# Second layer of a graph network on one core: the transposed one-hot matrix of odd blocks is made on ScalarE in two operations instead of on VectorE in one

## The chip, the cores and the metric

The kernel runs on one core of a Trainium2 chip. What counts is the device time of one execution in microseconds (us); the kernel before was timed three times, and one further execution was recorded with the hardware profiler. All durations below come from that profiled execution. Engines are named as in the profile: PE is TensorE, DVE is VectorE, ACT is ScalarE, POOL is GpSimd and SP is SyncE.

## The reference, cut to what matters

Two layers of a graph network over 3125 nodes and 50000 edges, the edges sorted by their destination. The first layer is a gated sum of messages; the change does not touch it. The second is attention over the edges that end in a node:

```
Q = (enh @ Wq + bq).reshape(N, H, D)          # H = 4 heads, D = 64
K = (enh @ Wk + bk).reshape(N, H, D)
V = (enh @ Wv + bv).reshape(N, H, D)
rel = rel_w[edge_relations]                    # 64 relations
mod_k = K[src] + 0.2 * rel[:, None, :]
scores = jnp.einsum('ehd,ehd->eh', Q[dst], mod_k) / D ** 0.5
seg_max = jax.ops.segment_max(scores, dst, num_segments=N)
ex = jnp.exp(scores - seg_max[dst])
denom = jax.ops.segment_sum(ex, dst, num_segments=N)
w = ex / denom[dst]
agg = jax.ops.segment_sum(w[:, :, None] * V[src], dst, num_segments=N)
```

`Q[dst]` and `rel[...]` are made by matrix products with a one-hot matrix: one row for each node of a window of 128 nodes (or for each relation), one column for each edge, a one where the edge belongs to the row.

## The kernel before, in words

The second layer cuts the sorted edges into 220 blocks of up to 256 edges, so that each block's destinations lie in one window of 128 nodes. Ten blocks make a batch; twenty (`KEEP`) make one turn of the buffers. Each engine has its own program, a software pipeline: in its step u it runs a list of stages, and a stage with lag l then works on block u - l. The engines meet only in semaphores, and each engine executes its list strictly in order.

What one block b needs, and who does it:

- SP loads the block's row of destinations and relations, spread over 128 partitions, into one of four slots of `block_row` (`load_block_row`, two DMAs). The slot is free again when the one-hot matrix of block b - 4 is done.
- POOL starts two indirect DMAs that gather 256 rows of keys and values (`gather_keys_values`, line L486). The buffers hold twenty blocks, so the gather of block b waits until DVE has weighted the values of block b - 20.
- DVE compares the row with the partition number: `one_hot_t` (L997), 128x512 bfloat16 in, float32r out, the transposed one-hot matrix `hot_t`. There are four buffers of it, which lie in `ht_hi`, `ht_lo` and `hot_more`.
- PE (`keys_and_queries`) transposes the gathered keys, adds the relation by a product with one half of `hot_t`, and then multiplies the window's queries `q_now` with the other half.
- ACT copies the window's queries (`fetch_query`, L699) and brings the keys from PSUM to SBUF (`copy_keys`, L705).
- DVE multiplies keys and queries (`products`, L1004) and adds the two halves (`pair_parts`, L1011); PE sums over each head and collects ten blocks in one PSUM bank.
- Seventeen steps later ACT makes the other one-hot matrix (`node_distances` L711, a Square, and `one_hot1` L718, a Relu), DVE weights the values (`weight_values`, L1075), PE sums them by node (`aggregate`), and DVE adds the sum to `agg` (`add_agg`, L1099).

After the last block e of each batch there is a chain for the segment maxima: ACT copies the scores, DVE runs `local_maxima` (L1020 to L1025) in its step e+3, `running_maxima` (L1036 to L1054) in step e+4 and `segment_maxima` (L1062 to L1068) in step e+5, with a PE product after each of the first two; then ACT takes the exponentials (`exponents`, L732, tile `e_row`), and PE and ACT bring them into columns for `weight_values`.

In what follows "ACT step b" is the step in which ACT runs `fetch_query` for block b and `copy_keys` for block b - 1; `one_hot1` for b - 17 and `node_distances` for b - 16 follow in it, and in step e+5 the `exponents` of the batch that ended with block e stand between `copy_keys` and `one_hot1`. "DVE step b" is the step with `one_hot_t` of block b, `products` of block b - 2, `add_agg` of block b - 19, `pair_parts` of block b - 2, `weight_values` of block b - 17 and, behind these, the maxima. The lists that say so:

```python
pipeline(act, [(fetch_query, 0), (copy_keys, 1), (copy_weights, 6), (exponents, 5), (one_hot1, 17), (node_distances, 16), (copy_scores, 2)],
         BLOCKS, KEEP, straight=True)
pipeline(dve, [(one_hot_t, 0), (products, 2), (rescale, 19), (add_agg, 19), (pair_parts, 2), (weight_values, 17), (local_maxima, 3),
               (running_maxima, 4), (segment_maxima, 5)], BLOCKS, KEEP, straight=True)
```

Of the kernel before, what the change touches and what calls it, by code (L numbers as in the profile page):

```python
# [35 lines left out]
KEEP = 2 * BATCH  # L36
BROWS = 4
# [8 lines left out]
def build(nc, x, src, dst, etype, ea, w1, wg, b_cat, w2, b2, ln0, query_col, wqkv, b_qkv, rel, wo, b_o, ln1, out):  # L46
    f32, i32, f32r, bf16 = mybir.dt.float32, mybir.dt.int32, mybir.dt.float32r, mybir.dt.bfloat16
    ALU, ACT, AX = mybir.AluOpType, mybir.ActivationFunctionType, mybir.AxisListType
# [10 lines left out]
    with ctx:  # L59
        def sem(name):  # L60
            return ctx.enter_context(nc.semaphore(name))

        def sems(name, n):
            return [sem(f"{name}{i}") for i in range(n)]

        def sb(where, name, shape, dt):
            return where.enter_context(nc.sbuf_tensor(name, shape, dt))
# [6 lines left out]
        iota_part = sb(ctx, "iota_part", [P, 1], f32)  # L74
        eps_col = sb(ctx, "eps_col", [P, 1], f32)
        one_col = sb(ctx, "one_col", [P, 1], f32)
# [72 lines left out]
        with l1:  # L149
# [16 lines left out]
            with qt:  # L166
# [8 lines left out]
                with a1:  # L175
# [3 lines left out]
                    block_row = sb(a1, "block_row", [P, BROWS, 2, CHUNK], bf16)  # L179
# [39 lines left out]
        def hot_t(turn):  # L219

            if turn % 4 >= 2:
                return hot_more[:, turn % 2, :, :]
            return (ht_hi if turn % 4 == 0 else ht_lo)[:].rearrange("p q c n -> p (q c n)").rearrange("p (k e) -> p k e", k=2)
# [31 lines left out]
        brow_in, kept_in = sems("brow_in", BROWS), sems("kept_in", BATCH)  # L255
        idx1_done, hot_t_done, key_ready, key_copied, query_fetched, query_ready, prod_done, paired, scores_ready = (
            sem(n) for n in ("idx1_done", "hot_t_done", "key_ready", "key_copied", "query_fetched", "query_ready",
                             "prod_done", "paired", "scores_ready"))
# [15 lines left out]
            sem(n) for n in ("x2_normed", "x2_scaled", "x2_scaled_early", "y_early_done", "y_late_done"))  # L274
        idx_seen, rel_in, rel_done, agg_zero = sem("idx_seen"), sem("rel_in"), sem("rel_done"), sem("agg_zero")
        segments_known, dist1_done = sem("segments_known"), sem("dist1_done")

        def after(engine, signal, n):

            if not isinstance(n, int) or n > 0:  # L280
                engine.wait_ge(signal, n)

        def pipeline(engine, stages, count, body, straight=False):

            rounds = count // body

            def step(k, u):
                for stage, lag in stages:  # L290
                    if isinstance(k, int) and not 0 <= body * k + u - lag < count:
                        continue
                    stage(k + (u - lag) // body, (u - lag) % body)


            peeled = -(-max(lag for _, lag in stages) // body) + 1
            for k in range(peeled):
                for u in range(body):
                    step(k, u)
            if straight:  # L300
                for k in range(peeled, rounds):
                    for u in range(body):
                        step(k, u)
            else:
                with engine.Fori(peeled, rounds) as k:
                    for u in range(body):
                        step(k, u)
            for u in range(max(lag for _, lag in stages)):
                step(rounds, u)
# [19 lines left out]
        def _(sp):  # L329
# [8 lines left out]
            for half in range(2):  # L338
                rows = slice(half * EDGE_DIM, (half + 1) * EDGE_DIM)
# [57 lines left out]
            def load_block_row(k, q):  # L397
                b = KEEP * k + q
                slot = q % BROWS
                after(sp, hot_t_done, b - BROWS + 1)  # L400
                for half in range(2):
                    sp.dma_start(block_row[half * RELS:(half + 1) * RELS, slot, :, :].rearrange("p k e -> p (k e)"),
                                 row_tab[ds(b, 1), half, :].to_broadcast([RELS, 2 * CHUNK])).then_inc(brow_in[slot], 16)
# [19 lines left out]
            for w in range(WINDOWS):  # L423
                q = w % 2
                after(sp, mix_done, w - 1)
                sp.dma_start(v_in[:, q, :], kv_tab[w * P:(w + 1) * P, HID:]).then_inc(v_arrived[q], 16)
            for w in range(WINDOWS):
                rows = min(P, NODES - w * P)
# [152 lines left out]
        def _(act):  # L581
            s = nc.scalar
# [109 lines left out]

            pipeline(act, [(enhance, 1), (normed(h2_done), 0), (high_parts, 3)], WPAD, 2)

            def fetch_query(k, q):
                b = KEEP * k + q
                w = act.value_load(win_i[0:1, ds(b, 1)], min_val=0, max_val=WINDOWS - 1)
                after(act, query_ready, b - 1)
                s.copy(q_now[:, q % 2, :, :].rearrange("p t f -> p (t f)"),  # L699
                       q_tab[:, ds(w, 1), :, :].rearrange("p o t f -> p (o t f)")).then_inc(query_fetched, 1)  # L700
# [35 lines left out]
            def copy_weights(k, q):  # L736
                if q % BATCH == BATCH - 1:
# [4 lines left out]

            node_phase_over(act)
            act.wait_ge(q_lo_done, WINDOWS)
            pipeline(act, [(fetch_query, 0), (copy_keys, 1), (copy_weights, 6), (exponents, 5), (one_hot1, 17), (node_distances, 16), (copy_scores, 2)],
                     BLOCKS, KEEP, straight=True)


# [31 lines left out]
        def _(dve):  # L780
# [209 lines left out]


            def one_hot_t(k, q):
                b = KEEP * k + q
                slot = q % BROWS
                dve.wait_ge(brow_in[slot], 32 * ((KEEP // BROWS) * k + q // BROWS + 1))
                after(dve, query_ready, b - 3)
                v.tensor_scalar(hot_t(q).rearrange("p k e -> p (k e)"), block_row[:, slot, :, :].rearrange("p k e -> p (k e)"),  # L997
                                iota_part[:], None, ALU.is_equal).then_inc(hot_t_done, 1)
# [166 lines left out]
        def _(pe):  # L1165
# [20 lines left out]
            for i in range(2):  # L1186
# [6 lines left out]
                e = i * (CHUNK - 1)  # L1193
# [123 lines left out]
            def keys_and_queries(k, q):  # L1317
                b = KEEP * k + q
                pe.wait_ge(kept_in[q % BATCH], 32 * (2 * k + q // BATCH + 1))
                pe.wait_ge(hot_t_done, b + 1)  # L1320
                after(pe, key_copied, b - 1)
                for c in range(2):
                    to = bank[q % 2][:, c * CHUNK:(c + 1) * CHUNK]
                    for i in range(2):
                        tr(to[:, i * P:(i + 1) * P], kept(q, c * P, P)[:, i, :], i == 0, False)
                    last = mm(to, rel_parts[:, c * P:(c + 1) * P], hot_t(q)[:, 1, :], False, True)
                last.then_inc(key_ready, 1)
                pe.wait_ge(query_fetched, b + 1)
                after(pe, prod_done, b - 1)
                for c in range(2):  # L1330
                    to = bank[2 + q % 2][:, c * CHUNK:(c + 1) * CHUNK]
                    for t in range(2):
                        last = mm(to, q_now[:, q % 2, t, c * P:(c + 1) * P], hot_t(q)[:, 0, :], t == 0, t == 1)
                last.then_inc(query_ready, 1)
# [35 lines left out]
            def aggregate(k, q):  # L1370
# [4 lines left out]
                for i in range(2):  # L1375
# [5 lines left out]
                     BLOCKS, KEEP, straight=True)  # L1381
# [3 lines left out]
            for w in range(WINDOWS + 2):  # L1385
                if w < WINDOWS:
                    q = w % 2
# [5 lines left out]
                if w >= 2:  # L1393
                    q = w % 2
# [59 lines left out]
```

## Time and profile before

| | |
|---|---|
| time, median of 3 runs | 1718.26 us (1716.55 to 1720.41) |
| time of the profiled execution | 1715.36 us |
| its span in the profile | 1713.6 us |
| busy: PE, DVE, ACT, POOL | 1501.5, 1509.0, 1190.4, 1027.2 us |
| instructions: PE, DVE, ACT, POOL | 10591, 3365, 2820, 1052 |
| start of the second layer's blocks | about 950 us (first gather at 950.8) |
| exponentials of the first and the last batch | 995.4 and 1604.9 us |

The span runs from the first to the last instruction; the execution's own time is 1.8 us longer. Busy time is the time in which an engine executes something; two instructions of one engine overlap by a tenth of a microsecond or so, so that the start of one to the start of the next is what an instruction costs its engine when nothing is waited for. A number in brackets at the end of a row of the timeline is the idle time before it and what ended it.

### The profile page before, as it was taken

How to read it: one execution, taken by the hardware profiler on the slowest of the kernel's cores; microseconds unless marked ns; L12 is line 12 of the kernel's file. 1: busy time of each engine (PE TensorE's matmuls, PEld its weight loads, DVE VectorE, ACT ScalarE, POOL GpSimd, SP SyncE). 2: the span in 40 equal slices, each digit the busy share in tenths (PEclk: the TensorE clock that was granted, in tenths of full speed). 3: DMA queues.
4: the chain of work that ended last, by engine and by line, in shares of the span. 5: the costliest groups of instructions: out<-in, count | busy, mean ns of one | idle time of the engine just before them, and what ended most of it. 6: DMA issues, size and time to landing. Idle time of an engine off the chain costs nothing. (4 is left out here: it accounts for less than half of the span.)

```text
span 1713.6 us, 40351 instructions
## 1 busy us (share of the span) xinstructions
PE 1501.5 (88%) x10591; PEld 1368.2 (80%) x10591; DVE 1509.0 (88%) x3365; ACT 1190.4 (69%) x2820; POOL 1027.2 (60%) x1052
## 2 busy tenths in 40 slices
PE   6879999999999999999549589899999999989744
PEld 3669999999999999998338478787887877777533
DVE  4559999999999999998778499999999999999777
ACT  1458888888888888886246367676777777777514
POOL 0446665666656665663270677777777777777074
PEclk9989999999999999999869899999999999999867
DMA  4356666666666666663022977777777777777423
GB/s 134 136 186 186 187 186 186 186 188 186 187 186 187 186 187 180 192 186 102 29 111 112 297 237 233 224 230 228 229 229 230 230 228 228 229 227 222 183 61 103
DMA packets 158122, 319.42 MB, mean 186 GB/s; under 512 B 29479, under 2 KB 96776, under 8 KB 157412
## 3 DMA queue, kind: packets, MB, share of 16 engines
q0 software_dynamic: 66560, 219.06, 43.8%
q1 hardware_dynamic: 91364, 98.01, 18.2%
q8 instruction: 88, 1.44, 0.3%
q14 instruction: 110, 0.90, 0.2%
HBM read 291.90 MB, written 25.06 MB: 185 GB/s over the span
## 5 line engine op out<-in xcount | busy, mean ns | idle before, releaser
L473 POOL DMA_INDIRECT gath<-edge_in_tab,idx x392 | 413.5, 1055 | 270.6 <-DVE gate_in L896 207.8
L1167 PE MATMUL bank<-weighted,hot 128*128 128x260 f32 x880 | 238.3, 395 | 32.0 <-ACT hot L718 30.3
L486 POOL DMA_INDIRECT kept_more<-kv_tab,idx x176 | 193.0, 1096 | 60.8 <-issue 37.8
L1167 PE MATMUL bank<-w_lo,relu_hi 128*128 128x256 f32 x784 | 221.8, 283 | 0.0
L1167 PE MATMUL bank<-w_hi,relu_lo 128*128 128x256 f32 x784 | 221.6, 283 | 0.0
L1167 PE MATMUL bank<-w_hi,relu_hi 128*128 128x256 f32 x784 | 221.1, 282 | 0.0
L1167 PEld LDWEIGHTS bank<-weighted,hot 128*128 128x128 f32 x880 | 153.3, 193 | 54.3 <-ACT hot L718 38.7
L625 ACT ACTIVATE relu_hi<-bank 128x512 fp32r<-128x512 f32 x196 | 117.6, 600 | 81.9 <-PE bank L1167 81.8
L486 POOL DMA_INDIRECT xs<-kv_tab,idx x132 | 141.5, 1072 | 49.4 <-issue 23.4
L486 POOL DMA_INDIRECT hs<-kv_tab,idx x132 | 146.8, 1112 | 40.2 <-issue 34.7
L1170 PE MATMUL bank<-ident,gath 128*128 128x128 f32 x784 | 150.2, 273 | 10.6 <-DMA gath<-edge_in_tab,idx 10.6
L1167 PEld LDWEIGHTS bank<-w_hi,relu_lo 128*128 128x128 f32 x784 | 150.4, 192 | 0.0
L711 ACT ACTIVATE dist<-iota_node,rel_col 128x128 f32<-128x128 f32 x440 | 150.1, 390 | 0.0
L1167 PEld LDWEIGHTS bank<-w_lo,relu_hi 128*128 128x128 f32 x784 | 148.9, 190 | 0.0
L1167 PEld LDWEIGHTS bank<-w_hi,relu_hi 128*128 128x128 f32 x784 | 148.9, 190 | 0.0
L699 ACT CAST q_now<-q_tab 128x512 fp32r x220 | 134.0, 609 | 14.2 <-issue 13.1
L1167 PE MATMUL bank<-ea_parts,w_edge_hi 128*128 128x256 f32 x392 | 143.4, 366 | 0.0
L915 DVE TENSOR_TENSOR msg_lo<-msg,msg_hi 128x512 fp32r<-128x512 f32 x196 | 135.7, 693 | 7.8 <-ACT msg_hi L636 1.8
L889 DVE SCALAR_TENSOR_TENSOR relu_lo<-bank,relu_hi 128x512 fp32r<-128x512 f32 x196 | 133.5, 681 | 6.8 <-ACT relu_hi L625 6.8
L905 DVE TENSOR_TENSOR msg<-bank,gate 128x512 f32<-128x512 f32 x196 | 134.2, 685 | 3.5 <-ACT gate L630 2.8
L636 ACT CAST msg_hi<-msg 128x512 fp32r x196 | 121.5, 620 | 20.3 <-DVE msg L905 1.8
L896 DVE TENSOR_TENSOR gate_in<-bank,gath 128x512 f32<-128x512 f32 x196 | 133.4, 680 | 0.0
(275 smaller groups left out, 4904.8 us busy)
## 6 DMA issues: line engine op xcount, KB each, us to landing
block_row<-row_tab SPq DMA_DIRECT2D x440, 64.0 KB
ea_in<-in_ea SPq DMA_DIRECT2D x392, 64.0 KB
kv_tab<-qkv_row SPq DMA_DIRECT2D x26, 258.0 KB, 2.3
edge_in_tab<-node_row SPq DMA_DIRECT2D x26, 256.0 KB, 2.0
gath<-edge_in_tab,idx POOLq DMA_INDIRECT x392
xs<-in_x SPq DMA_DIRECT2D x1, 3328.0 KB, 13.2
rows_tab<-xs SPq DMA_DIRECT2D x1, 3328.0 KB, 9.3
rows_tab<-hs SPq DMA_DIRECT2D x1, 3328.0 KB, 10.9
```

The source lines that it names most:

```text
L473: g.indirect_dma_start(gath[:, q, i, :], None, edge_in_tab, bass.IndirectOffsetOnAxis(ap=idx[:, half, q, i:i + 1], axis=0)).then_inc(gath_ ...
L486: g.indirect_dma_start(kept(u, 0, KVW)[:, i, :], None, kv_tab, bass.IndirectOffsetOnAxis(ap=idx1[:, half, u % BATCH, i:i + 1], axis=0)).th ...
L625: s.activation(relu_hi[:, c % 2, :], bank[c % 2][:], ACT.Relu).then_inc(relu_hi_done, 1)
L636: s.copy(msg_hi[:, b % 2, :, :].rearrange("p i f -> p (i f)"), msg[:, ds(m, 1), :].rearrange("p o f -> p (o f)")).then_inc(msg_hi_done, 1)
L699: s.copy(q_now[:, q % 2, :, :].rearrange("p t f -> p (t f)"), q_tab[:, ds(w, 1), :, :].rearrange("p o t f -> p (o t f)")).then_inc(query_f ...
L711: last = s.activation(dist1[:, q % 2, i, :], iota_node[:], ACT.Square, bias=rel_col[:, ds(b, 1), i], scale=-1.0)
L889: v.scalar_tensor_tensor(relu_lo[:, c % 2, :], in0=bank[c % 2][:], scalar=0.0, in1=relu_hi[:, c % 2, :], op0=ALU.max, op1=ALU.subtract).th ...
L896: v.tensor_tensor(gate_in[:, c % 2, :].rearrange("p (i f) -> p i f", i=2), bank[2 + c % 2][:].rearrange("p (i f) -> p i f", i=2), gath[:, ...
L905: v.tensor_tensor(msg[:, c % MSGS, :], bank[4 + c % 2][:], gate[:, c % 2, :], ALU.mult).then_inc(msg_done, 1)
L915: v.tensor_tensor(msg_lo[:, b % 2, :, :].rearrange("p i f -> p (i f)"), msg[:, ds(m, 1), :].rearrange("p o f -> p (o f)"), msg_hi[:, b % 2 ...
L1167: return nc.tensor.matmul(out_, lhsT=lhs, rhs=rhs, start=start, stop=stop)
L1170: return nc.tensor.matmul(out_, lhsT=in_, rhs=ident[:], is_transpose=True, start=start, stop=stop)
```

## The change

For odd blocks `one_hot_t` returns without doing anything, and ACT makes the matrix instead: `odd_squares` computes (row - partition number) squared into `hot_t`, and `odd_one_hot_t` turns this in place into Relu(1 - x), which is 1 where the difference is zero and 0 elsewhere. Both run over 128x512 elements with a bias that is read from a column in SBUF. They stand at the head of ACT's list, with lags 0 and 1, and all of ACT's other lags grow by 2, so that every ACT step now begins with one of the two: the Relu of block b + 1 in an even step b, the Square of block b + 2 in an odd one. Two new semaphores tell PE and SP of the odd blocks; `hot_t_done` now counts the even ones.

```diff
@@ load_block_row (SP)
-                after(sp, hot_t_done, b - BROWS + 1)
+                if q % 2:
+                    after(sp, odd_hot_done, (KEEP // 2) * k + q // 2 - BROWS // 2 + 1)
+                else:
+                    after(sp, hot_t_done, (KEEP // 2) * k + q // 2 - BROWS // 2 + 1)
@@ scalar
+            def odd_squares(k, q):
+                if q % 2 == 0:
+                    return
+                b, slot = KEEP * k + q, q % BROWS
+                act.wait_ge(brow_in[slot], 32 * ((KEEP // BROWS) * k + q // BROWS + 1))
+                after(act, query_ready, b - 3)
+                s.activation(hot_t(q).rearrange("p k e -> p (k e)"), block_row[:, slot, :, :].rearrange("p k e -> p (k e)"),
+                             ACT.Square, bias=iota_part[:], scale=-1.0).then_inc(odd_squared, 1)
+
+            def odd_one_hot_t(k, q):
+                if q % 2 == 0:
+                    return
+                t = (KEEP // 2) * k + q // 2 + 1
+                act.wait_ge(odd_squared, t)
+                rows = hot_t(q).rearrange("p k e -> p (k e)")
+                s.activation(rows, rows, ACT.Relu, bias=one_col[:], scale=-1.0).then_inc(odd_hot_done, 1)
...
-            pipeline(act, [(fetch_query, 0), (copy_keys, 1), (copy_weights, 6), (exponents, 5), (one_hot1, 17), (node_distances, 16), (copy_scores, 2)],
+            pipeline(act, [(odd_one_hot_t, 1), (odd_squares, 0), (fetch_query, 2), (copy_keys, 3), (copy_weights, 8), (exponents, 7), (one_hot1, 19),
+                           (node_distances, 18), (copy_scores, 4)],
                      BLOCKS, KEEP, straight=True)
@@ one_hot_t (DVE)
+                if q % 2:
+                    return
@@ keys_and_queries (PE)
-                pe.wait_ge(hot_t_done, b + 1)
+                if q % 2:
+                    pe.wait_ge(odd_hot_done, (KEEP // 2) * k + q // 2 + 1)
+                else:
+                    pe.wait_ge(hot_t_done, (KEEP // 2) * k + q // 2 + 1)
```

ACT's program in its steps e+5 (from the exponentials on) and e+6, before the change; `hot` and `dist` are `hot1` and `dist1`, `bank` is PSUM, TENSOR_LOAD and ISA rows read the window's number:

```order
L732 ACTIVATE e_row<-ln_sb 40x256
L734 ACTIVATE factor<-bank 128x4
L718 ACTIVATE hot<-dist,one_col 128x256
L711 ACTIVATE dist<-iota_node,rel_col 128x128 x2
L697 TENSOR_LOAD win_i
L697 ISA x2
L699 ISA
L699 COPY q_now<-q_tab 128x512
L705 COPY hs<-bank 128x2x256
L741 COPY weight_col<-bank 128x80
L718 ACTIVATE hot<-dist,one_col 128x256
L711 ACTIVATE dist<-iota_node,rel_col 128x128 x2
```

The same two steps after the change, and the first row of step e+7:

```order
L753 ACTIVATE e_row<-ln_sb 40x256
L755 ACTIVATE factor<-bank 128x4
L739 ACTIVATE hot<-dist,one_col 128x256
L732 ACTIVATE dist<-iota_node,rel_col 128x128 x2
L705 ACTIVATE hot_more<-block_row,iota_part 128x512
L718 TENSOR_LOAD win_i
...
L720 COPY q_now<-q_tab 128x512
L726 COPY kept_more<-bank 128x2x256
L762 COPY weight_col<-bank 128x80
L739 ACTIVATE hot<-dist,one_col 128x256
L732 ACTIVATE dist<-iota_node,rel_col 128x128 x2
L714 ACTIVATE hot_more<-hot_more,one_col 128x512
```

A Square over `block_row` now stands ahead of the query copy of step e+6, and a Relu over the same tile ahead of step e+7; nothing else in the two steps has moved.

DVE's program at the end of step e+3 and the beginning of step e+4, an odd one, before the change:

```order
L1021 SCALAR_TENSOR_TENSOR ln_sb<-steps_in,s_row 40x256
L1025 TENSOR_SCALAR row_ends<-turn_of,ln_sb 40x10 x2
L997 TENSOR_SCALAR hot_more<-block_row,iota_part 128x512
L1004 TENSOR_TENSOR kept_more<-bank,kept_more 128x2x256
L1092 TENSOR_LOAD win_i
```

The same place after the change, in a batch whose keys lie in `xs`:

```order
L1045 SCALAR_TENSOR_TENSOR ln_sb<-steps_in,s_row 40x256
L1049 TENSOR_SCALAR row_ends<-turn_of,ln_sb 40x10 x2
L1028 TENSOR_TENSOR xs<-bank,xs 128x2x256
```

The comparison between the maxima and the products is gone; the rest stands as it stood.

## Rows read from the trace of the kernel before

**Rows 1.** Busy us of PE, PEld, DVE, ACT, POOL (instructions); clock, DMA share, GB/s

```profile
1023.75:1579.48 555.73, 507.99 (x3231) 441.62 (x3230) 539.90 (x1312) 409.18 (x1026) 425.37 (x400) 1.00 0.78 228
```

**Rows 2.** ACT's exponentials: all 22 (ns min/median/max, starts), and three in the timeline

```profile
L732 ACT ACTIVATE e_row<-ln_sb x22: 416/417/419, 995.4 to 1604.9; 40x256 f32<-40x256 f32 x22
...
1023.75 0.42 ACT L732 ACTIVATE e_row<-ln_sb 40x256 f32<-40x256 f32 x1 [3.30 <-DVE ln_sb L1068]
...
1316.08 0.42 ACT L732 ACTIVATE e_row<-ln_sb 40x256 f32<-40x256 f32 x1 [4.36 <-DVE ln_sb L1068]
...
1579.48 0.42 ACT L732 ACTIVATE e_row<-ln_sb 40x256 f32<-40x256 f32 x1 [3.68 <-DVE ln_sb L1068]
```

**Rows 3.** Waits between 1023.75 and 1579.48: total us, times, longest us

```profile
ACT e_row L732 <- DVE ln_sb L1068: 69.8, 19, 4.4
...
POOL xs L486 <- DVE weighted L1075: 10.3, 23, 1.4
...
POOL kept_more L486 <- DVE weighted L1075: 6.1, 15, 1.8
```

**Rows 4.** ACT in order of time after the exponentials of one batch

```profile
1286.46 0.42 ACT L732 ACTIVATE e_row<-ln_sb 40x256 f32<-40x256 f32 x1 [3.54 <-DVE ln_sb L1068]
...
1287.82 0.61 ACT L699 CAST q_now<-q_tab 128x512 fp32r x1
...
1289.22 0.23 ACT L741 COPY weight_col<-bank 128x80 f32<-128x80 f32 x1 [0.31 <-PE bank L1170]
1289.34 0.51 ACT L718 ACTIVATE hot<-dist,one_col 128x256 f32<-128x256 f32 x1
1289.75 0.68 ACT L711 ACTIVATE dist<-iota_node,rel_col 128x128 f32<-128x128 f32 x2
1290.33 0.61 ACT L699 CAST q_now<-q_tab 128x512 fp32r x1
1290.84 0.58 ACT L705 COPY hs<-bank 128x512 f32<-128x512 f32 x1
...
1292.32 0.61 ACT L699 CAST q_now<-q_tab 128x512 fp32r x1
```

**Rows 5.** DVE in order of time, steps e+3 and e+4 of the next batch

```profile
1304.15 0.69 DVE L1004 TENSOR_TENSOR kept_more<-bank,kept_more 128x512 f32<-128x512 f32 x1 [0.31 <-ACT kept_more L705]
...
1307.84 0.47 DVE L997 TENSOR_SCALAR hot_more<-block_row,iota_part 128x512 fp32r<-128x512 bf16 x1
1308.24 0.67 DVE L1004 TENSOR_TENSOR kept_more<-bank,kept_more 128x512 f32<-128x512 f32 x1
```

**Rows 6.** Two of ACT's groups by form, whole execution (busy us, mean ns)

```profile
L718 ACT ACTIVATE hot<-dist,one_col 128x256 f32<-128x256 f32 x220 | 112.1, 510 | 2.8 <-PE bank L1167 2.3
L732 ACT ACTIVATE e_row<-ln_sb 40x256 f32<-40x256 f32 x22 | 9.2, 417 | 81.8 <-DVE ln_sb L1068 81.8
```

**Rows 7.** PE in order of time, from one aggregation to the next

```profile
1290.17 1.04 PE L1167 MATMUL bank<-weighted,hot 128*128 128x260 f32 x4
...
1292.63 0.60 PE L1167 MATMUL bank<-weighted,hot 128*128 128x260 f32 x2
```

**Rows 8.** Waits for `block_row` (us, times), and DVE's comparisons of blocks 0 and 4

```profile
DMA block_row<-row_tab: 15.3, 7
...
960.63 0.49 DVE L997 TENSOR_SCALAR ht_hi<-block_row,iota_part 128x512 fp32r<-128x512 bf16 x1 [10.46 <-DMA block_row<-row_tab]
...
968.23 0.49 DVE L997 TENSOR_SCALAR ht_hi<-block_row,iota_part 128x512 fp32r<-128x512 bf16 x1 [0.53 <-DMA block_row<-row_tab]
```

**Rows 9.** Two of POOL's gathers and the DVE comparisons that ran beside them (timeline)

```profile
1288.50 1.42 POOL L486 DMA_INDIRECT hs<-kv_tab,idx  x1 [0.30 <-issue]
...
1298.77 0.95 POOL L486 DMA_INDIRECT kept_more<-kv_tab,idx  x1 [0.30 <-issue]
...
1288.62 0.47 DVE L997 TENSOR_SCALAR ht_hi<-block_row,iota_part 128x512 fp32r<-128x512 bf16 x1
...
1298.81 0.48 DVE L997 TENSOR_SCALAR ht_hi<-block_row,iota_part 128x512 fp32r<-128x512 bf16 x1
```

More of the change, by code:

```diff
@@ L276, in build @@
         segments_known, dist1_done = sem("segments_known"), sem("dist1_done")
+        odd_squared, odd_hot_done = sem("odd_squared"), sem("odd_hot_done")
         def after(engine, signal, n):
```

## The prediction, made before the changed kernel had run

> **What bounds the kernel now.** Read first the busy time of the engines over the nineteen whole batches in the middle of the second layer [rows 1], from the exponentials at 1023.75 to those at 1579.48 [rows 2]: 555.73 us, so 29.25 us for a batch of ten blocks. DVE is busy for 539.90 of it, 97%; PE for 507.99, 91%; POOL for 425.37 and ACT for 409.18, 77% and 74%. By these shares alone DVE is the bound and ACT has a quarter of its time to give away.
>
> The waits [rows 3] correct this twice. POOL hardly waits for anybody: its gathers were held by `weight_values` 38 times for 16.4 us in all. 0.30 us stands ahead of every gather, also where no other engine is waited for [rows 9], so the real waiting is about 16.4 - 38 x 0.30 = 5 us, 0.26 us a batch. POOL alone would then need 29.25 - 0.26 = 29.0 us. And ACT's free time is not spread out: 69.8 us of it, 3.7 us a batch, is one wait, for the exponentials' input, at the end of the chain of the maxima. In that wait ACT can't do other work, since it takes its list in order. So the third thing to read is the order of events in one period, from one batch's exponentials to the next: ACT at its beginning [rows 4] and DVE at its end [rows 5].
>
> **What the change removes.** From DVE five comparisons a batch. One costs 1308.24 - 1307.84 = 0.40 us from its start to the next [rows 5], so 2.0 us a batch: DVE's own work falls from 539.90 / 19 = 28.4 to 26.4 us. PE's work does not change; SP's loads keep their number.
>
> **What it adds.** On ACT ten operations of 128x512 a batch, one at the head of each step. The trace has no such operation with a bias column in SBUF. The copy of the queries has the same shape and no bias: 1290.84 - 1290.33 = 0.51 us to the next start [rows 4]. The bias: over 256 columns an operation with a bias column takes 510 ns and one without 417 ns [rows 6], so 0.09 us. I take x = 0.51 + 0.09 = 0.60 us. From below, 0.51, if the bias costs nothing. From above: 128 columns with a bias cost 0.29 us ((1290.33 - 1289.75) / 2), 256 cost 1289.75 - 1289.34 = 0.41 [rows 4], so 512 by the same slope 0.65.
>
> The Trainium skill speaks against the move (page "ScalarE: Activation LUTs", section Rules for kernel authors): operations such as relu or add belong on VectorE, not on ScalarE. The trace agrees for this matrix: 0.40 us on DVE against 2 x 0.60 on ACT by the estimate above. By that rule alone a batch would lose 10 x 0.60 - 5 x 0.40 = 4.0 us of engine time, and by the busy shares alone it would gain; neither is the price, which the loop below sets.
>
> **Where it lies.** ACT's step without the new operation takes 1292.32 - 1290.33 = 1.99 us when nothing is waited for; with it 2.59. PE's step takes 1292.63 - 1290.17 = 2.46 us [rows 7]. So in the steps between two chains ACT becomes the slowest, and DVE has to wait: `products` of block b - 2 needs `copy_keys`, which stands in ACT step b - 1. This closes a loop. The period T of a batch is at least, with e the last block of the batch and T counted from its exponentials:
>
> - rest of ACT step e+5 (exponentials, factor, `one_hot1`, distances): 1287.82 - 1286.46 = 1.36 us [rows 4];
> - ACT step e+6: 1.99 + x, and 1289.34 - 1289.22 = 0.12 for the weights' copy;
> - ACT steps e+7 to e+11: 5 (1.99 + x);
> - ACT step e+12 up to the end of `copy_keys` of block e+11: x + 0.51 + 0.58, and 0.03 until DVE starts;
> - DVE from `products` of block e+11, in its step e+13, through the three maxima of the next batch to the next exponentials: 1316.08 - 1304.15 = 11.93 us [rows 2, 5]. In that sample too DVE had just waited for ACT's keys. The comparison of the odd step e+14 leaves it: 11.93 - 0.40 = 11.53. Those of e+13 and e+15 stay.
>
> The sum is 14.54 + 7x + 11.53 = 26.07 + 7x. With x = 0.60 it is 30.27 us, with 0.51 29.64 and with 0.65 30.62. Before, x was 0 and this loop took 26.07 + 0.40 = 26.5 us, hidden under the 29.25 that DVE and POOL need. The saving on DVE lands almost wholly in steps in which DVE now waits for ACT; during the chain ACT waits for DVE. The two take turns, each with work enough for most of the period. The point from which this decides is x = (29.25 - 26.07) / 7 = 0.45 us, below the least bound.
>
> The period grows by 30.27 - 29.25 = 1.02 us, over nineteen periods 19.4 us. The first period (995.4 to 1023.75, 28.35 us [rows 2]) has no `one_hot1` yet in ACT's steps e+6 and e+7 and no distances in the first: 30.27 less 0.41, 0.41 and 0.58 [rows 4], +0.5. In the last (1579.48 to 1604.9, 25.4 us) the blocks run out, ACT's steps are short, and DVE's three saved comparisons count: -1.
>
> **The added waits.** The Square waits for the block's row, and behind it stand `fetch_query` and `copy_keys` of earlier blocks, for which PE and DVE wait. At the start rows come late: the slot of block 0 was free at 960.63 + 0.49, and its next user, block 4, started at 968.23 [rows 8], so a load takes 7.1 us from the free slot to the data. Odd slots are now freed by the Relu, an ACT operation and a step later than by DVE. I estimate 2 to 4 us until the first batch is through, and take 3. Later a row has from the Relu of block b - 4 (in ACT step b - 5, done about 0.75 into it) to the Square of block b (head of step b - 2): 3 x 2.59 - 0.75 = 7.0 us, just enough. SP's loads of even rows stand between the odd ones in one queue and are freed by DVE as before. The Square's other wait, for the queries of block b - 4, asks for less than `fetch_query` in the same step asks already. PE finds the odd matrix a step earlier than it needs it.
>
> The removed comparisons might also help POOL: a gather took 1.42 us where a comparison began 0.12 us into it, and 0.95 where one began 0.04 us into it [rows 9]. The Trainium skill (page "SBUF — State Buffer", section Who interferes with whom) says that VectorE and GpSimd share a port pair, which a `tensor_scalar` in a 2-port mode holds for its whole length. The trace is of two minds, as these two gathers show. By the rule at its fullest each comparison that goes would free 1.42 - 0.95 = 0.47 us, POOL would need 29.0 - 5 x 0.47 = 26.6 us, and the loop would stand at 30.27 as without it.
>
> Sum, against the profiled execution's 1715.36 us: 19.4 + 0.5 - 1 + 3 = 21.9, so 1737.3. The median of the three runs is 2.9 us above that execution, so **1740 us** in the median. By the bounds of x alone: 1728 (19 x 0.39 + 2) and 1747 (19 x 1.37 + 2.5), each with the 2.9.
>
> **The rivals.** *Faster: ACT's idle time takes the work after all.* For it: DVE's 97% against ACT's 74%. ACT's work grows by 6.0 us, to 409.18 / 19 + 6.0 = 27.5 us, still under 29.25. If the maxima do not hold ACT as I read it, POOL is next at 29.0 us: 19 x 0.25 = 5 us less, 1713; with gathers a little shorter, 1709. Two of the 17 chances below are for gathers that free themselves wholly from the comparisons (1.42 to 0.95 us each time): then ACT's 27.5 us is next, 19 x 1.75 = 33 us less, 1685; the page named above gives the reason. Against the rival: ACT's long wait is there in every batch [rows 3]. The Trainium skill (page "Perfetto Trace Analysis", section Optimizing Scalar/DVE Operations) advises this move when DVE is saturated; this trace shows DVE saturated, and shows also that the chain leaves ACT idle at one place only. 17 in 100.
>
> *Rows arrive late in every period.* If a load takes 8 us rather than 7 (more than 4 x 2.46 - 0.47 = 9.4 is excluded: DVE takes a row four steps after the last use of its slot, and its seven waits for rows, 15.3 us, are those of the start [rows 8]), the row of e+12 comes 1 us too late, ACT stands still in front of its Square, and the period takes another 1 us: 19 us more, 1759. It decides from 7.0 us on. 12 in 100.
>
> *No difference.* The operations overlap more than the trace's other ones and cost 0.48 us or less from start to start, and the start of the blocks costs nothing: 26.07 + 7 x 0.48 = 29.43, so up to 19 x 0.18 = 3.4 us more, 1718 to 1722. 11 in 100.
>
> **Chances and range.** The loop at its price has the remaining 60 in 100, between 1724 and 1750. To hold 8 in 10 the range takes in the low bound and part of the late rows: 1712 to 1753. A measurement can tell about 0.2%, 3.4 us. Faster by more than that 0.17, within it 0.11, slower 0.72.
>
> **What would show it.** Between exponentials 30.3 us instead of 29.25. DVE with fresh idle time, some 30.3 - 26.4 = 3.9 us a batch, ended by ACT's key copies, in the steps between the chains; ACT still waiting some 3 us a batch for the exponentials' input, but hardly for PE's keys; POOL waiting longer for `weight_values`. The new operations with 0.7 us of their own and 0.60 from start to start. Wrong would be: DVE waiting for nothing, ACT's wait for the maxima gone, or ACT waiting for `block_row` beyond the first batch.

## The result, and the profile after

The changed kernel took 1742.5 us in the median of six runs (1739.72 to 1743.79), the kernel before in the same comparison 1718.0 us (six runs, 1716.22 to 1720.41). The ratio is 1.0142 with a 95% interval from 1.0129 to 1.0155: slower by 24.5 us. The profiled execution took 1743.62 us, its span is 1741.9 us, 28.3 us more than the span before.

The busy time of the engines over the same nineteen whole batches as in [rows 1]; the columns are the same.

```profile
1026.84:1605.49 578.65, 523.40 (x3230) 441.89 (x3230) 517.08 (x1217) 510.02 (x1216) 388.77 (x399) 1.00 0.75 219
```

The stretch has grown from 555.73 to 578.65 us: 30.46 us a batch instead of 29.25, 1.21 more. ACT's busy time rose by 100.8 us, DVE's fell by 22.8, and now no engine is busy for more than 91% of the stretch (PE 90, DVE 89, ACT 88). That every engine has about a tenth of its time free, and the program is slower all the same, points to an order of events rather than to one full engine. The exponentials of the changed kernel, as in [rows 2]:

```profile
L753 ACT ACTIVATE e_row<-ln_sb x22: 416/417/418, 998.7 to 1632.6; 40x256 f32<-40x256 f32 x22
...
1300.77 0.42 ACT L753 ACTIVATE e_row<-ln_sb 40x256 f32<-40x256 f32 x1 [3.66 <-DVE ln_sb L1092]
...
1331.21 0.42 ACT L753 ACTIVATE e_row<-ln_sb 40x256 f32<-40x256 f32 x1 [3.61 <-DVE ln_sb L1092]
```

The nineteen periods lie between 30.36 and 30.73 us, almost without scatter. The waits in this stretch (total us, times, longest), as in [rows 3]:

```profile
ACT e_row L753 <- DVE ln_sb L1092: 66.9, 19, 3.7
...
ACT ht_lo L705 <- DMA block_row<-row_tab: 0.3, 1, 0.3
...
DVE kept_more L1028 <- ACT kept_more L726: 17.1, 30, 0.9
DVE hs L1028 <- ACT hs L726: 15.7, 27, 0.9
...
POOL xs L490 <- DVE weighted L1099: 20.2, 19, 1.8
...
POOL hs L490 <- DVE weighted L1099: 15.0, 10, 1.8
...
POOL kept_more L490 <- DVE weighted L1099: 4.7, 12, 1.3
```

ACT waits for almost nothing but the exponentials' input, 3.5 us a batch; between two of these waits it works nearly without a gap. DVE waits 57 times, 32.8 us in all, for ACT's key copies. POOL's gathers wait 39.9 us for `weighted` now; before it was 17.0 us, the 16.4 of [rows 3] and 0.6 more ahead of `hs`, which the prediction had left out. One period in order of time shows how these fit together; ACT and DVE in the timeline of the changed kernel:

```profile
1302.13 0.71 ACT L705 ACTIVATE ht_lo<-block_row,iota_part 128x512 fp32r<-128x512 bf16 x1
1302.74 0.60 ACT L720 CAST q_now<-q_tab 128x512 fp32r x1
...
1304.84 0.71 ACT L714 ACTIVATE ht_lo<-ht_lo,one_col 128x512 fp32r<-128x512 f32 x1
1305.46 0.61 ACT L720 CAST q_now<-q_tab 128x512 fp32r x1
...
1318.94 0.59 ACT L726 COPY kept_more<-bank 128x512 f32<-128x512 f32 x1
...
1303.86 0.69 DVE L1028 TENSOR_TENSOR hs<-bank,hs 128x512 f32<-128x512 f32 x1 [0.85 <-ACT hs L726]
...
1311.78 0.69 DVE L1028 TENSOR_TENSOR hs<-bank,hs 128x512 f32<-128x512 f32 x1 [0.40 <-ACT hs L726]
...
1319.57 0.69 DVE L1028 TENSOR_TENSOR kept_more<-bank,kept_more 128x512 f32<-128x512 f32 x1
```

The Square costs ACT 1302.74 - 1302.13 = 0.61 us to the next start, the Relu 1305.46 - 1304.84 = 0.62. ACT's part of the loop goes from the exponentials at 1300.77 to the key copy of its step e+12, which ends at 1318.94 + 0.59 = 1319.53, and DVE's `products` at 1319.57: 18.80 us. DVE then needs 1331.21 - 1319.57 = 11.64 us through the three maxima to the next exponentials. 18.80 + 11.64 = 30.44 us is this period by the way it is cut. What the rows add is that neither half holds a wait: ACT has no gap from 1300.77 to 1319.53, DVE takes the keys up 0.04 us later, and from there to the exponentials no row of DVE names one. The two halves lie one behind the other and fill the period. The meeting at 1319.57 is close: DVE's last wait for keys that the profile names is the one at 1311.78, so it came to this `products` only just in time itself.

### The profile page after: what moved, and what is told of

The parts are those of the page before. It is cut to its first block and busy times, and to the rows that moved or that the text cites. A ratio compares the mean times of both kernels' runs of the same rounds, so it can differ in the third digit from the quotient of the medians.

```text
span 1741.9 us, 40516 instructions
## 1 busy us (share of the span) xinstructions
PE 1519.7 (87%) x10591; PEld 1369.6 (79%) x10591; DVE 1480.2 (85%) x3255; ACT 1306.4 (75%) x3040; POOL 987.7 (57%) x1052
## 5 line engine op out<-in xcount | busy, mean ns | idle before, releaser
L490 POOL DMA_INDIRECT kept_more<-kv_tab,idx x176 | 174.0, 989 | 72.7 <-issue 38.1
L490 POOL DMA_INDIRECT hs<-kv_tab,idx x132 | 135.0, 1023 | 72.2 <-issue 30.3
L490 POOL DMA_INDIRECT xs<-kv_tab,idx x132 | 134.3, 1018 | 70.6 <-issue 22.5
```

The costliest lines, as they stand in the source:

```text
L490: g.indirect_dma_start(kept(u, 0, KVW)[:, i, :], None, kv_tab, bass.IndirectOffsetOnAxis(ap=idx1[:, half, u % BATCH, i:i + 1], axis=0)).th ...
```

## The experiments

All ratios are to the kernel before, timed beside them on the same chip: 1721.08 us for the first four, 1719.63 us for the last three. A period is the mean over the nineteen between the second and the twenty-first exponentials, as above, unless said otherwise.

### The removal alone

DVE leaves the odd comparisons out, but for those of blocks 1 and 3, and nobody makes them; PE uses the old matrices. SP and PE wait for counts that fit this, which are not shown here.

```diff
@@ one_hot_t (DVE), from the kernel before
+                if q % 2 and b >= BROWS:
+                    return
```

> DVE leaves out the comparisons of odd blocks from block 5 on and nobody makes them instead (PE multiplies with the stale matrices of blocks 1 and 3, so the second layer's numbers are wrong). Loop theory (ACT's steps between two chains and DVE's chain take turns): ACT's step stays at 1.99 us, its loop needs 26.1 us, DVE's own work falls from 28.4 to 26.4 us a batch, so the period falls from 29.25 to between 27.3 and 28.2 us and the kernel to between 1677 and 1698 us. Rival, POOL is the next bound at 29.0 us: period 29.0, 1713 us.

Measured: 1708.75 us, ratio 0.9927 (0.9907 to 0.9947); the period is (1571.74 - 1024.09) / 19 = 28.82 us. Both expectations missed: the saving of 2.0 us of DVE's work is worth 0.43 us, not 1.0 to 2.0, and POOL did not hold the period at 29.0 either. The stretch of this kernel, with the columns of [rows 1]:

```profile
1024.09:1571.74 547.65, 504.75 (x3230) 444.67 (x3230) 510.00 (x1217) 408.77 (x1026) 397.89 (x400) 1.00 0.80 232
```

PE's waits in this stretch say who holds it:

```profile
PE bank L1172 <- ACT hot L721: 26.9, 19, 1.7
PE bank L1175 <- DMA kept_more<-kv_tab,idx: 8.5, 14, 1.3
PE bank L1175 <- DMA xs<-kv_tab,idx: 6.4, 13, 1.1
PE bank L1175 <- DMA hs<-kv_tab,idx: 0.3, 1, 0.3
```

And PE's waits in the kernel before, between 1023.75 and 1579.48:

```profile
PE bank L1167 <- ACT hot L718: 26.7, 19, 1.7
PE bank L1170 <- DMA xs<-kv_tab,idx: 9.0, 17, 1.3
PE bank L1170 <- DMA kept_more<-kv_tab,idx: 8.0, 12, 1.9
PE bank L1170 <- DMA hs<-kv_tab,idx: 2.0, 5, 0.7
PE bank L1167 <- DVE shrink L1054: 0.5, 2, 0.3
```

But for 0.5 us before, PE waits in neither kernel for DVE or for ACT's key copies; what lies between its work is the first aggregation behind each exponentials (1.4 us a batch, the same in both) and gathered rows that come late (19.0 us before, 15.2 now). So PE, though less busy than DVE, sets the pace here, and by the same rows it was a bound of the kernel before, beside DVE. This is a reading of waits: no run shortened PE's work, and PE's busy time is no fixed price, since the same matmuls took 504.75 us here and 523.40 in the changed kernel. Of the 8.1 us by which the stretch became shorter 3.2 us are PE's busy time, 3.8 us late rows and 0.5 us the wait for `shrink`; DVE's freed time became idle (547.65 - 510.00 = 37.7 us, before 15.8). The DMA engines moved 232 GB/s in this stretch and 228 before, so they were not at the limit of their rate in the kernel before.

### The addition alone

ACT makes the odd matrices as in the changed kernel, and DVE then makes them again, so that nothing is taken from DVE. SP, as in the kernel before, waits for DVE's comparison of every block (not shown).

```diff
@@ one_hot_t (DVE), from the changed kernel
                 if q % 2:
-                    return
+                    dve.wait_ge(odd_hot_done, (KEEP // 2) * k + q // 2 + 1)
@@ keys_and_queries (PE)
-                if q % 2:
-                    pe.wait_ge(odd_hot_done, (KEEP // 2) * k + q // 2 + 1)
-                else:
-                    pe.wait_ge(hot_t_done, (KEEP // 2) * k + q // 2 + 1)
+                pe.wait_ge(hot_t_done, b + 1)
```

> ACT makes the matrices of odd blocks, and DVE makes them again into the same buffers, as before the change. Loop theory: seven operations of 0.615 us on ACT's part of the loop, and the comparison of step e+14 back in DVE's part: 30.44 + 0.40 = 30.85 us, up to 31.25 where that of step e+12 counts too; 1750 to 1759 us. The saving on DVE would then be worth 0.4 to 0.8 us of its 2.0 us a batch in the changed kernel. Rival, the busy shares set the time: the saving of 2.0 us a batch is lost in full, 32.4 us, 1784 us.

Measured: 1752.98 us, ratio 1.0184 (1.0163 to 1.0204). The second and the twenty-first exponentials:

```profile
1029.11 0.42 ACT L750 ACTIVATE e_row<-ln_sb 40x256 f32<-40x256 f32 x1 [3.94 <-DVE ln_sb L1089]
...
1614.28 0.42 ACT L750 ACTIVATE e_row<-ln_sb 40x256 f32<-40x256 f32 x1 [3.87 <-DVE ln_sb L1089]
```

(1614.28 - 1029.11) / 19 = 30.80 us, as expected. With the kernel before, the removal and the change this makes a square of four periods: 29.25 us with nothing, 28.82 with the removal alone, 30.80 with the addition alone, 30.46 with both. The addition costs 1.55 to 1.64 us a batch whether or not the removal is there; the removal gives back 0.43 without it and 0.34 with it, of 2.0 us of work. The comparison of step e+14, the only one of the five that stands in DVE's part of the loop, was given 0.40 us by the prediction; that the 0.34 comes near it is in part chance. Over the nineteen periods DVE's part takes 11.84 us on average in the addition alone and 11.64 in the changed kernel, 0.20 less; the other 0.15 lies ahead of it, where DVE takes up the keys 0.20 us after the copy in the one and 0.06 in the other.

### A second Square

The same Square is done twice, the second behind the first by a semaphore, so that ACT has five more operations a batch.

```diff
@@ odd_squares (ACT), from the changed kernel
-                s.activation(hot_t(q).rearrange("p k e -> p (k e)"), block_row[:, slot, :, :].rearrange("p k e -> p (k e)"),
-                             ACT.Square, bias=iota_part[:], scale=-1.0).then_inc(odd_squared, 1)
+                for again in range(2):
+                    if again:
+                        act.wait_ge(odd_squared, 2 * ((KEEP // 2) * k + q // 2) + 1)
+                    s.activation(hot_t(q).rearrange("p k e -> p (k e)"), block_row[:, slot, :, :].rearrange("p k e -> p (k e)"),
+                                 ACT.Square, bias=iota_part[:], scale=-1.0).then_inc(odd_squared, 1)
```

> The Square of each odd block runs twice, the second behind the first, with the same result. Loop theory: four of the five added operations of a batch (those of ACT steps e+6, e+8, e+10 and e+12) lie on the loop, at 0.62 to 0.75 us each with the wait between them: period 30.44 + 2.5 to 3.0 = 32.9 to 33.4 us, 1790 to 1801 us. Rival, ACT is full: all five count, 33.5 to 34.2 us, 1802 to 1816 us. Rival, late rows hold ACT up: the added time hides in the waiting for rows, under 31.5 us, under 1763 us.

Measured: 1814.28 us, ratio 1.054 (1.0518 to 1.0562). That is inside the rival's range, where ACT would be full. The trace decides against it all the same; one period of it:

```profile
1303.12 0.42 ACT L756 ACTIVATE e_row<-ln_sb 40x256 f32<-40x256 f32 x1 [2.77 <-DVE ln_sb L1095]
...
1304.48 1.47 ACT L708 ACTIVATE hot_more<-block_row,iota_part 128x512 fp32r<-128x512 bf16 x2
1305.85 0.62 ACT L723 CAST q_now<-q_tab 128x512 fp32r x1
...
1324.42 0.57 ACT L729 COPY xs<-bank 128x512 f32<-128x512 f32 x1
...
1336.77 0.42 ACT L756 ACTIVATE e_row<-ln_sb 40x256 f32<-40x256 f32 x1 [2.94 <-DVE ln_sb L1095]
...
1325.03 0.69 DVE L1031 TENSOR_TENSOR xs<-bank,xs 128x512 f32<-128x512 f32 x1 [0.77 <-ACT xs L729]
```

ACT still stands idle for 2.8 to 2.9 us before each exponentials, so it is not full. The loop is there with both halves: 1325.03 - 1303.12 = 21.91 us on ACT, and 1336.77 - 1325.03 = 11.74 on DVE, 33.65 in all; the mean of the nineteen periods is 33.79. What I had wrong is the price of the added operation: two Squares took 1305.85 - 1304.48 = 1.37 us to the next start, so the second one 1.37 - 0.61 = 0.76, more than the expectation had counted with. Four of the five stand in ACT's part, and 18.80 + 4 x 0.76 = 21.84. Five would have made 18.80 + 5 x 0.76 = 22.60. The mechanism holds, and the time fell to the rival by the size of x. Most of the 0.15 us more is the wait between the two Squares: in all 95 pairs the second starts 0.74 to 0.75 us after the first, 0.03 us after its end, where an operation that has nothing to wait for starts 0.61 us after a Square, about 0.1 ahead of its end. Of the mean, some 0.1 us on ACT's half and 0.16 on DVE's (11.80 us on average against 11.64) stay unexplained.

### The same two operations, behind the key copies

```diff
@@ scalar's list, from the changed kernel
-            pipeline(act, [(odd_one_hot_t, 1), (odd_squares, 0), (fetch_query, 2), (copy_keys, 3), (copy_weights, 8), ...
+            pipeline(act, [(fetch_query, 2), (copy_keys, 3), (odd_one_hot_t, 1), (odd_squares, 0), (copy_weights, 8), ...
```

> The Square and the Relu stand behind copy_keys in ACT's step and no longer ahead of fetch_query; same operations, same number. Loop theory: the operation of step e+12 falls behind the key copy for which DVE waits, so six instead of seven lie on the loop: period 30.44 - 0.62 = 29.8 us, 1729 to 1732 us. Rival, ACT's total work or the busy shares set the time: nothing changes, 30.4 us, 1742 us.

Measured: 1729.15 us, ratio 1.0046 (1.0029 to 1.0062). The second and the twenty-first exponentials:

```profile
1024.61 0.42 ACT L753 ACTIVATE e_row<-ln_sb 40x256 f32<-40x256 f32 x1 [2.81 <-DVE ln_sb L1092]
...
1592.52 0.42 ACT L753 ACTIVATE e_row<-ln_sb 40x256 f32<-40x256 f32 x1 [2.97 <-DVE ln_sb L1092]
```

(1592.52 - 1024.61) / 19 = 29.89 us. ACT's busy time, its operations and DVE's are those of the changed kernel; only the place within a step differs, and one operation of seven falls out of the path: 30.46 - 29.89 = 0.57, about one x. It is ACT's part that became shorter, from 18.76 us between the exponentials and the end of the key copy to 18.16, on average over the nineteen periods. That is nearly half of the 1.21 us which the change cost.

### Four blocks of ten, in the chain or between the chains

Here ACT makes the matrices of four blocks of each batch instead of five, in two places. A helper `made` tells SP and PE which semaphore and count stands for a block; the two kernels differ in one line. In the first, the operations lie on ACT in the steps e+2 to e+6, around the maxima; in the second in the steps e+7 to e+11, between the chains.

```diff
@@ blocks made by ACT, first kernel
+        on_act = [q for q in range(KEEP) if q % BATCH in (3, 4, 5, 6)]
@@ blocks made by ACT, second kernel
+        on_act = [q for q in range(KEEP) if q % BATCH in (8, 9, 0, 1)]
@@ odd_squares, odd_one_hot_t (ACT)
-                if q % 2 == 0:
+                if q not in on_act:
                     return
@@ one_hot_t (DVE)
-                if q % 2:
+                if q in on_act:
                     return
```

> ACT makes the matrices of four blocks of each ten, odd or even: those at places 3 to 6 of a batch (counted from 0), that is blocks e+14 to e+17 after the batch that ended with e. Their eight operations stand in ACT steps e+12 to e+16, mostly in the time in which ACT waits for the maxima; DVE makes the other six. Loop theory: on ACT's part of the loop lie two operations instead of seven, so it needs about 27 us; the two comparisons of DVE steps e+14 and e+15 leave DVE's part of the chain, 0.4 us more than the removal run, whose period was 28.82; period 28.4 us, 1699 to 1706 us. Rival, POOL is the bound at 29.0: 1713. Rival, the sums of the engines' work set the time: the same as the next kernel.

> The same, but the four blocks are those at places 8, 9, 0 and 1, that is e+9 to e+12: as many operations on ACT and as few on DVE as in the kernel before this one, but all eight stand in ACT steps e+7 to e+11, between two chains. Loop theory: eight operations of 0.615 us on ACT's part instead of seven, and the comparison of step e+14 back in DVE's part: 30.44 + 0.62 + 0.40 = 31.45 us, 1760 to 1766 us. Rival, the sums set the time: no difference to the four in the chain.

Measured: 1718.2 us in the chain, ratio 0.999 (0.9973 to 1.0006); 1776.54 us between the chains, ratio 1.0314 (1.0282 to 1.0347). The same operations on the same engines, and 58 us apart. That decides between a loop and sums of work, since sums are equal. Both sizes missed. Of the second kernel, one period:

```profile
1283.67 0.42 ACT L759 ACTIVATE e_row<-ln_sb 40x256 f32<-40x256 f32 x1 [4.44 <-DVE ln_sb L1098]
...
1300.89 0.59 ACT L732 COPY xs<-bank 128x512 f32<-128x512 f32 x1
...
1302.87 0.59 ACT L732 COPY xs<-bank 128x512 f32<-128x512 f32 x1
...
1315.70 0.42 ACT L759 ACTIVATE e_row<-ln_sb 40x256 f32<-40x256 f32 x1 [4.45 <-DVE ln_sb L1098]
...
1301.51 0.69 DVE L1034 TENSOR_TENSOR xs<-bank,xs 128x512 f32<-128x512 f32 x1 [0.41 <-ACT xs L732]
...
1304.02 0.68 DVE L1034 TENSOR_TENSOR xs<-bank,xs 128x512 f32<-128x512 f32 x1
```

The period is 32.03 us in most cases (mean 32.10). DVE's end of it, 1315.70 - 1304.02 = 11.68 us from `products` of step e+13, is that of the changed kernel. But the key copy for these products ended at 1302.87 + 0.59 = 1303.46, and DVE took it up 0.56 us later: it had got the keys of the step before only at 1301.51, and its own step takes 2.51 us where ACT's step, now without an added operation, takes 1302.87 - 1300.89 = 1.98. So the path leaves ACT one step earlier than I had counted.

The first kernel should have come to a period of 28.4 us and has (1579.98 - 1025.83) / 19 = 29.17; PE's waits in that stretch:

```profile
PE bank L1197 <- ACT hot L745: 21.0, 19, 1.6
PE bank L1200 <- DMA xs<-kv_tab,idx: 12.2, 19, 1.6
PE bank L1200 <- DMA kept_more<-kv_tab,idx: 10.5, 18, 1.3
```

This is PE's picture of the kernel before again, and the two entries move against each other: behind the exponentials PE waits 5.7 us less than before, for gathered rows 3.7 us more.

### Two blocks of ten, in the chain

```diff
@@ blocks made by ACT
-        on_act = [q for q in range(KEEP) if q % BATCH in (3, 4, 5, 6)]
+        on_act = [q for q in range(KEEP) if q % BATCH in (3, 4)]
```

> Only the blocks at places 3 and 4 (e+14 and e+15) on ACT, the two whose comparisons stand in DVE's part of the chain. Loop theory: one operation on ACT's part, the same two comparisons gone from the chain: the same 28.4 us as with four, 1699 to 1706 us, although DVE keeps 0.8 us a batch more. Rival, DVE's total work is what is left: 29.25 less 0.8, against 29.25 less 1.6 with four, so 0.8 us a batch or 16 us slower than with four.

Measured: 1716.73 us in the median of ten runs (1712.61 to 1719.31), ratio 0.9974 (0.9957 to 0.999). It is faster than the kernel before by 0.26%, close to what can be told apart, and about 1.7% faster than the changed one by the two ratios (0.9974 / 1.0142 = 0.983). The expected 28.4 us were missed here too, and the nineteen periods of its profile do not show the gain, since theirs were 29.25 us before: the mean period is (1578.90 - 1022.18) / 19 = 29.30 us, with single periods from 28.41 to 30.86 and one of 33.26. That four blocks or two make no difference of note is what the loop theory expected, and it speaks against DVE's total work, by which two blocks were to be 16 us slower than four. It agrees with the first experiment too: two comparisons more or fewer on DVE are hardly seen as long as PE sets the pace. PE waits 20.1 us behind the exponentials here and 25.2 us for gathered rows, again 6.6 us less than before and 6.2 us more. Why the rows come later in these two kernels is open: their gathers take less of POOL's time than before (416.86 and 417.90 us busy against 425.37), so the length of the gathers alone does not tell it, and the DMA engines moved 229 and 228 GB/s, as before.

## Why the prediction came out as it did

**The loop.** It is what sets the time. Predicted were 30.27 us a period, 14.54 + 7x on ACT and 11.53 on DVE; measured are 30.46, and in one period 18.80 and 11.64. The difference of 0.19 lies on both halves: ACT's took 18.80 us instead of 18.74, since x is 0.61 to 0.62 instead of 0.60, and DVE's is 0.11 longer. That ACT and DVE take turns was shown from three sides: the addition alone carries the cost; the same operations in another place of a step give one x back; and eight operations between the chains cost 58 us more than eight in the chain.

**The sum.** The terms of the prediction, against the two profiled executions:

| | predicted | measured |
|---|---|---|
| up to the first exponentials | +3 | +3.3 (998.7 against 995.4) |
| first period | +0.5 | -0.2 (28.14 against 28.35) |
| nineteen periods | +19.4 | +22.9 (578.65 against 555.73) |
| last period | -1 | +1.6 (27.06 against 25.45) |
| behind the last exponentials | 0 | +0.7 |
| sum | +21.9 | +28.3 |

The medians lie 24.5 us apart, less than the two profiled executions, since that of before was 2.6 us below its median in this comparison and that of after 1.1 above. The 1740 us came from 1715.36 + 21.9 and 2.9 for the median, and 1742.5 was measured. That it came so near is in part luck: the sum was 6.4 us short, 3.5 of it in the nineteen periods and 2.6 in the last, and 4.0 of it were made up for by the 2.9 for the median, since the changed kernel's profiled execution lay 1.1 us above its median and not 2.9 below.

**The first period** was mis-sized. In it the prediction took away the one-hot matrices of two steps and the distances of one, but the rest of step e+5 holds neither of them either:

```profile
999.08 0.71 ACT L705 ACTIVATE ht_lo<-block_row,iota_part 128x512 fp32r<-128x512 bf16 x1
```

The first Square starts 0.4 us after the first exponentials at 998.7, where the sum had 1.36. With that the +0.5 becomes -0.5; -0.2 was measured.

**The last period** is the step that failed: its sign was wrong. I had taken ACT's steps to be short in it, as the blocks run out. ACT and DVE in the last period:

```profile
1614.75 0.72 ACT L714 ACTIVATE hot_more<-hot_more,one_col 128x512 fp32r<-128x512 f32 x1
...
1616.49 0.69 DVE L1028 TENSOR_TENSOR hs<-bank,hs 128x512 f32<-128x512 f32 x1 [0.40 <-ACT hs L726]
...
1618.17 0.42 DVE L1123 TENSOR_TENSOR agg<-agg,bank 128x260 f32 x1 [0.42 <-DVE agg L1112]
```

Four added operations still lie between 1605.49 and 1615.47, DVE waits for key copies until 1616.49, and from the `agg` at 1618.17 the time to the last exponentials is 14.38 us, before 14.39. So the beginning of that period pays as every other does, and the end saves nothing, since the chain there has the same length in both kernels. The three saved comparisons that I had counted (of blocks 215, 217 and 219) lie in steps in which DVE waits for keys, or just ahead of one.

**DVE's idle time.** I expected 3.9 us a batch; it is (578.65 - 517.08) / 19 = 3.24, of which 1.73 are named waits for key copies. DVE's busy time fell by 1.2 us a batch, from 28.4 to 27.2, and not by 2.0. The comparisons did go: the durations of DVE's instructions, added up one by one, fell from 626.8 to 584.9 us, 2.2 a batch. What fell beside them is the time in which two neighbours overlap, which counts once as busy, as an instruction that has to wait starts only after the end of the one ahead of it. The sign and the place are as predicted, and the amount does not enter the sum.

**What bounded the kernel before.** Here the first part of the prediction was wrong, without effect on the time. It read DVE's 97% and POOL's 29.0 us as the next bounds. The removal alone came to 28.82 us, under POOL's supposed bound, and with DVE idle for 37.7 us of the stretch: PE, with its waits behind the exponentials and for late rows, held it. As said there, that is read from PE's waits and not shown by a run. The saving on DVE was therefore worth little in either kernel, 0.34 to 0.43 us of 2.0. The Trainium skill (page "Perfetto Trace Analysis", section Optimizing Scalar/DVE Operations) says that giving work to ScalarE may make sense when VectorE is saturated. The trace does not bear it out here: VectorE at 97% gave work away and the time rose by 1.4%; with two blocks in the chain the same move gained 0.26% in the median and nothing in the nineteen periods of its profile.

**The rivals.** *Faster, ACT's idle time takes the work:* ACT's wait for the exponentials is 66.9 us, before 69.8 [rows 3]; that time stayed where it was and took nothing. *Rows late in every period:* ACT waited for `block_row` once in the nineteen batches, 0.3 us, so the slots' rhythm does not count; nearly all waits for rows lie at the start, as in [rows 8], where the first exponentials came 3.3 us later:

```profile
DMA block_row<-row_tab: 36.6, 9
```

This is the total of the whole execution, with the number of waits. *No difference:* x would have had to be 0.48 or less, and it was 0.61.

## What to carry to other kernels

Before moving work to an engine with free time, ask where in the order of events that time lies: an engine that works through its list in order and waits at one point has nothing to give away between two such points, and a share of busy time does not show that. What is saved on the fullest engine counts only in the steps in which others wait for it, which here left 0.34 to 0.43 us of 2.0. The list of what the *other* engines wait for gives a hint beforehand: PE waited for DVE 0.5 us in nineteen batches, and ACT's long wait for DVE was for the maxima, not for the comparisons. The same operations cost 3% or nothing here by the step in which they stand, so the place is the first thing to try.

## What was unexpected of the hardware

**Gathers are stretched by some VectorE instructions and not by others.** The prediction had suspected the comparisons [rows 9]. Two gathers of the kernel before, and what DVE ran at their start:

```profile
1302.69 1.57 POOL L486 DMA_INDIRECT kept_more<-kv_tab,idx  x1 [0.30 <-issue]
1304.56 0.95 POOL L486 DMA_INDIRECT kept_more<-kv_tab,idx  x1 [0.30 <-issue]
...
1302.41 0.42 DVE L1011 TENSOR_TENSOR hs<-hs 128x256 f32<-128x256 f32 x1
1302.75 0.69 DVE L1075 TENSOR_TENSOR weighted<-kept_more,weight_col 128x520 f32<-128x520 f32 x1
...
1304.15 0.69 DVE L1004 TENSOR_TENSOR kept_more<-bank,kept_more 128x512 f32<-128x512 f32 x1 [0.31 <-ACT kept_more L705]
```

Over the nineteen batches of the kernel before, the 119 gathers that began while DVE ran `products` or `add_agg` (L1004 and L1099, one input in PSUM) took 0.95 us on average and at most 0.96. The 68 that began in `pair_parts` (L1011, both inputs in SBUF) took 1.32 us on average and at most 1.97, the 64 that began in `weight_values` (L1075, both in SBUF) 1.13, and the 59 that began in a comparison 1.07. A gather that begins in `pair_parts` runs on into `weight_values`, as the first of the two above, and in the changed kernel the 51 that began in `pair_parts` took 0.99 us and the 60 in `weight_values` 1.31, so what each of the two does by itself is not shown. In the changed kernel DVE's rhythm shifted, 162 of 380 gathers began in the two harmless instructions, 40 while DVE stood idle (before 8), and the mean over all fell from 1.104 to 1.013 us. So POOL's 29.0 us were no fixed price: they held for DVE's order of events before. The Trainium skill (page "SBUF — State Buffer", section Who interferes with whom) says that a VectorE instruction with two inputs in SBUF contends with a GpSimd instruction that reads SBUF, and one with at most one SBUF input, outside the 2-port modes, does not. The trace agrees for these: 0.95 us under the two instructions with one SBUF input, up to 1.97 where one with two was running. The comparisons have one SBUF input as well and took 1.07: 1.12 us where the gather began 0.17 us into the comparison, 0.99 where it began 0.33 into it, as if it waited for the comparison's end. By that rule they would have to run in a 2-port mode, which no run here shows.

**A wait between two operations of one engine.** The second of two Squares on ACT, with a semaphore wait for the first between them, added 0.76 us where a single one costs 0.61. In the trace it started 0.03 us after the end of the first, in all 95 pairs, while an operation that has nothing to wait for starts about 0.1 us ahead of the end of the one before it. So a dependence on the operation just ahead cost the overlap, 0.13 us here.
